# End of the program: batch 3's chain ahead of batch 2's experts, in another part of PSUM

## The edit

The steps of the last rounds stand in a table, `LATE`. The last row tile's four exponentials and maskings all stand in round 33, its sum over heads is made on VectorE alone, and its `mean_turned` uses the PSUM of the scores (`ML`), as batch 3's steps 0 to 4 do (`psum(b)`) in place of `TT`. Batch 3's steps come first in their rounds. Batch 2's experts are divided into single ones, one hidden and one output at a time, between batch 3's steps 0 to 3. Batch 3's feed-forward activations go to `big` in place of `shared`. The replacements of `TT` by `at_` in VectorE's steps and in the rest of TensorE's are left out below.

```diff
@@ -299,9 +299,9 @@
         def tails_at(g):
-            steps_ = [(b, g - NH * R * (b + 1) - NH + (b == B - 1)) for b in range(B)]
-            if g >= TILES + NH:
-                steps_ = steps_[::-1]
+            if g > TILES:
+                return LATE[g - TILES]
+            steps_ = [(b, g - NH * R * (b + 1) - NH) for b in range(B - 1)]
             return [(b, i) for b, i in steps_ if FIRST <= i <= LAST]
         def mean_at(g):
@@ -318,6 +318,31 @@
         FIRST, LAST = -1, 8
         HIDDEN = {4: (0, 1), 5: (2,), 6: (3, 4), 7: (5, 6, 7)}
         OUTPUTS = {5: (0, 1), 6: (2, 3), 7: (4, 5), 8: (6, 7)}
+        ADDED = dict(OUTPUTS)
+
+        BL = B - 2
+        HIDDEN_L = {4: (0, 1), 5: (2,), 6: (3,), 6.5: (4,), 7: (5,), 7.25: (6,), 7.5: (7,)}
+        OUTPUTS_L = {5: (0, 1), 6: (2,), 6.5: (3,), 7: (4,), 7.25: (5,), 7.5: (6,), 8: (7,)}
+        ADDED_L = {5: (0, 1), 6.5: (2, 3), 7.25: (4, 5), 8: (6, 7)}
+        LATE = {1: [(BL, 5)], 2: [(BL, 6), (B - 1, -1)], 3: [(B - 1, 0), (BL, 6.5)], 4: [(B - 1, 1), (BL, 7)],
+                5: [(B - 1, 2), (BL, 7.25)], 6: [(B - 1, 3), (BL, 7.5), (BL, 8)], 7: [(B - 1, 4)], 8: [(B - 1, 5)],
+                9: [(B - 1, 6)], 10: [(B - 1, 7)], 11: [(B - 1, 8)]}
+
+        def of(b, table, late):
+            return late if b == BL else table
+
+        def psum(b):
+
+            return S[:, 0:1024].rearrange("p (a n) -> p a n", a=2) if b == B - 1 else TT
+
+        ML = S[:, 1024:2048].rearrange("p (a n) -> p a n", a=2)
+
+        def mean_psum(t):
+            return ML if t == B * R - 1 else M
+
+        def ffn_hidden(b):
+
+            return big[:, 1024:1024 + FT * T].rearrange("p (f t) -> p f t", f=FT) if b == B - 1 else gT
         def queries_at(g):
@@ -513,7 +538,7 @@
                     pool.wait_ge(lnsum_ready, t)
                     pool.tensor_tensor(ebias[:, :], ngmax[:, :], lnsum[:, :], ALU.subtract).then_inc(ebias_ready, 1)
-                if 1 <= t <= B * R and k == 2:
+                if 1 <= t < B * R and k == 2:
                     su = s[:, (t - 1) % 2]
                     pool.wait_ge(masked_ready, NH * (t - 1) + 2)
@@ -702,28 +727,29 @@
                     act.wait_ge(aT_ps, 4 * t + g + 1)
                     w = min(4, GC - 4 * g)
                     rows_ = P if w == 4 else GL
-                    A(aT[0:rows_, 4 * g:4 * g + w, :], M[0:rows_, g % 2, 0:w * P].rearrange("p (g d) -> p g d", d=P),
+                    A(aT[0:rows_, 4 * g:4 * g + w, :], mean_psum(t)[0:rows_, g % 2, 0:w * P].rearrange("p (g d) -> p g d", d=P),
                       ACT.Copy).then_inc(aT_ready, 1)
             def context(t):
                 act.wait_ge(c_ps, t + 1)
                 if t >= 2 and t % R == 0:
                     act.wait_ge(film_ps, t // R)
-                A(cT[:, t % R * P:(t % R + 1) * P], M[:, 0, 0:P], ACT.Copy).then_inc(c_ready, 1)
+                A(cT[:, t % R * P:(t % R + 1) * P], mean_psum(t)[:, 0, 0:P], ACT.Copy).then_inc(c_ready, 1)
             def tail(b, i):
+                at_, gT_ = psum(b), ffn_hidden(b)
                 if i == 3:
                     act.wait_ge(n3T_ps, b + 1)
-                    A(hT[:, :], TT[:, 0, 0:T], ACT.Identity, scale=col("ffn_g"), bias=col("ffn_b")).then_inc(hT_ready, 1)
+                    A(hT[:, :], at_[:, 0, 0:T], ACT.Identity, scale=col("ffn_g"), bias=col("ffn_b")).then_inc(hT_ready, 1)
                     for f in range(FT):
                         act.wait_ge(h1_ps, FT // 2 * b + f // 2 + 1)
-                        A(gT[:, f, :], TT[:, 1 - f // 2, (f % 2) * T:(f % 2 + 1) * T], ACT.Gelu,
+                        A(gT_[:, f, :], at_[:, 1 - f // 2, (f % 2) * T:(f % 2 + 1) * T], ACT.Gelu,
                           bias=col("ffn_b1", f)).then_inc(gT_ready, 1)
                 if i == 4:
                     act.wait_ge(x2T_ps, b + 1)
-                    A(x2T[:, :], TT[:, 0, 0:T], ACT.Copy).then_inc(x2T_ready, 1)
-                for e in HIDDEN.get(i, ()):
+                    A(x2T[:, :], at_[:, 0, 0:T], ACT.Copy).then_inc(x2T_ready, 1)
+                for e in of(b, HIDDEN, HIDDEN_L).get(i, ()):
                     if e >= 2:
                         act.wait_ge(eo_ps, NE * b + e - 1)
                     for f in range(FT):
@@ -763,7 +789,7 @@
                     if k == 1:
                         exponents(t - 1, 0)
                         exponents(t - 1, 1)
-                    if k == 2:
+                    if k == (2 if t < B * R else 1):
                         exponents(t - 1, 2)
                         exponents(t - 1, 3)
                 if g + AHEAD < TILES and k == 2:
@@ -970,7 +996,10 @@
             def mean_turned(t):
-                if outs[0]:
+                at_ = mean_psum(t)
+                if t == B * R - 1:
+                    pe.wait_ge(s_ready, 2 * TILES)
+                elif outs[0]:
                     pe.wait_ge(eo_used, outs[0])
                 pe.wait_ge(added, 3 * (t + 1))
                 for g in range(4):
@@ -978,61 +1007,62 @@
                         pe.wait_ge(aT_ready, 4 * t + g - 1)
                     for i in range(4 * g, min(4 * g + 4, GC)):
                         w = P if i < GC - 1 else GL
-                        ins = nc.tensor.transpose(M[0:w, g % 2, (i % 4) * P:(i % 4 + 1) * P],
+                        ins = nc.tensor.transpose(at_[0:w, g % 2, (i % 4) * P:(i % 4 + 1) * P],
                                                   avg[:, i * P:i * P + w], ident[:, :])
                     ins.then_inc(aT_ps, 1)
                 pe.wait_ge(aT_ready, 4 * (t + 1))
                 for i in range(GC):
                     w = P if i < GC - 1 else GL
-                    ins = mm(M[:, 0, 0:P], V[0:w, i, :], aT[0:w, i, :], start=(i == 0), stop=(i == GC - 1))
+                    ins = mm(at_[:, 0, 0:P], V[0:w, i, :], aT[0:w, i, :], start=(i == 0), stop=(i == GC - 1))
                 ins.then_inc(c_ps, 1)
                 pe.wait_ge(c_ready, t + 1)
             def tail(b, i):
+                at_, gT_ = psum(b), ffn_hidden(b)
                 if i == 0:
                     if b == 0:
                         pe.wait_ge(kf_ready, 1)
                         pe.wait_ge(params_ready, 2)
-                    if b >= 1:
+                    if b >= 1 and b < B - 1:
                         pe.wait_ge(eg_ready, FT * NE * b)
                     for j, name in enumerate(("film_in", "film_out")):
                         for r in range(R):
-                            ins = mm(TT[:, j, r * T:(r + 1) * T], cT[:, r * P:(r + 1) * P], wt(name, 0, 2 * D), start=True, stop=True)
+                            ins = mm(at_[:, j, r * T:(r + 1) * T], cT[:, r * P:(r + 1) * P], wt(name, 0, 2 * D), start=True, stop=True)
                     ins.then_inc(film_ps, 1)
                 if i == 1:
...
@@ -1045,7 +1075,7 @@
                     for r in range(R):
                         ins = mm(M[:, 1, r * D:(r + 1) * D], wdT[:, r * P:(r + 1) * P], moe_b2[:, :], start=True, stop=True)
                     ins.then_inc(mb_ps, 1)
-                hidden, outputs = list(HIDDEN.get(i, ())), list(OUTPUTS.get(i, ()))
+                hidden, outputs = (list(of(b, *tables).get(i, ())) for tables in ((HIDDEN, HIDDEN_L), (OUTPUTS, OUTPUTS_L)))
                 while hidden or outputs:
                     if hidden:
                         expert_hidden(b, hidden.pop(0))
@@ -1059,6 +1089,8 @@
             def expert_hidden(b, e):
                 for f in range(FT):
+                    if e == 0 and f == 0 and b == B - 1:
+                        pe.wait_ge(eg_ready, FT * NE * b)
                     if e >= 1 and f % 2 == 0:
                         pe.wait_ge(eg_ready, FT * (NE * b + e - 1) + f + 2)
                     ins = mm(TT[:, f // 2, (f % 2) * T:(f % 2 + 1) * T], moe_w1[:, e, f, :], x2T[:, :],
@@ -1516,8 +1549,8 @@
                     dve.wait_ge(mb_ps, b + 1)
                     link(TTN(acc[:, :, :], M[:, 1, 0:T].rearrange("p (r d) -> p r d", r=R), acc[:, :, :], ALU.add))
-                if i in OUTPUTS:
-                    experts_added(b, OUTPUTS[i])
+                if i in of(b, ADDED, ADDED_L):
+                    experts_added(b, of(b, ADDED, ADDED_L)[i])
                 if i == LAST:
                     if b >= 1:
                         dve.wait_ge(out_stored, 16 * b)
@@ -1556,18 +1589,24 @@
                     if k == 1:
                         if g >= TILES:
                             summed(t - 1)
+                            for b, i in tails_at(g):
+                                tail(b, i)
                         masked(t - 1, 0)
                         masked(t - 1, 1)
-                    if k == 2:
+                    if k == (2 if t < B * R else 1):
                         masked(t - 1, 2)
                         masked(t - 1, 3)
-                        if t == B * R:
-
-                            for h in (2, 3):
-                                dve.wait_ge(masked_ready, NH * (t - 1) + h + 1)
```

(37 more changed lines are left out.)

## What the kernel has to compute

```python
x = layernorm(x + mamba(x))                                   # first third of the program
# cross attention of 4 x 256 text rows to 1601 vision rows, 4 heads
scores = einsum('bthd,bghd->bhtg', x@Wq, ctx@Wk) / sqrt(32)   # masked with -inf
topv, topi = top_k(scores, 32);  probs = softmax(topv)
attn_mean = zeros.at[topi].set(probs).mean(heads)             # B, 256, 1601
c = (attn_mean @ (ctx@Wv)) * text_mask
h = layernorm(x)*g_in + b_in
h = h*(1 + gate*scale_in(c)) + gate*shift_in(c)
y = irfft(rfft(h) * Kf)[:256] + h*D_skip                      # done with DFT matrices
y = y*(1 + gate*scale_out(c)) + gate*shift_out(c)
xt = x + y
xt = xt + gelu(layernorm(xt)@W1 + b1)@W2 + b2
x = layernorm(x + layernorm(xt))
# 8 experts, two per row by the router
w = two largest of softmax(x@router_w.T + router_b), normalised, else 0
out = sum_e w[:, e] * (gelu(x@w1[e].T + b1[e])@w2[e].T + b2[e])
return layernorm(x + out)                                     # 4, 256, 128
```

## The kernel as it stood

| | |
|---|---|
| time, median of 3 runs | 757.46 us (755.28 to 1237.95) |
| time of the profiled execution | 757.84 us |
| its span | 756.0 us |
| TensorE busy | 516.5 us (68%) |
| VectorE busy | 577.6 us (76%) |
| ScalarE busy | 419.1 us (55%) |
| GpSimd busy | 151.8 us (20%) |
| granted TensorE clock, mean | 0.829 of full speed |

### Profiler output for the unedited kernel

The page is one execution under the profiler, slowest core; times in us unless marked ns, Lnnn a source line. Parts: engine busy times, 40 slices in busy tenths (PEclk is TensorE's granted clock), DMA queues, the critical chain, the costliest instruction groups (busy, mean ns, idle before and its releaser), DMA issues.

```text
span 756.0 us, 8585 instructions
## 1 busy us (share of the span) xinstructions
PE 516.5 (68%) x2626; PEld 390.2 (52%) x2626; DVE 577.6 (76%) x1917; ACT 419.1 (55%) x692; POOL 151.8 (20%) x159
## 2 busy tenths in 40 slices
PE   2355757467577955674758879867978737695596
PEld 1234536355566522251635657635757636584386
DVE  2997897887879796979879888789898796655322
ACT  1849837246323454657366687476787564940162
POOL 1461025232010000403123013024023024100000
PEclk9658679878869975776795989998989968899689
DMA  8100000000024000000100000100000000000000
GB/s 251 55 0 1 0 0 2 0 1 0 1 94 169 1 0 1 0 2 0 34 0 0 2 1 0 41 1 1 1 0 1 9 0 2 0 1 8 0 1 7
DMA packets 6750, 13.07 MB, mean 17 GB/s; under 512 B 2237, under 2 KB 5418, under 8 KB 6314
## 3 DMA queue, kind: packets, MB, share of 16 engines
q1 hardware_dynamic: 6698, 12.48, 5.3%
HBM read 11.81 MB, written 0.52 MB: 16 GB/s over the span
## 4 chain that ended last, share of the span: by engine, by line
PE 37%; DVE 34%; ACT 16%; issue 9%; POOL 2%; DMA 1%; DVEq 0%; SPq 0%; POOLq 0%; ACTq 0%
PE M L1075 6%; PE TT L1064 6%; PE M L846 6%; DVE big L1433 5%; DVE cand L1357 5%; PE M L987 4%; DVE big L1174 3%; DVE big L1180 3%; DVE big L1167 3%; PE S L913 2%; ACT big L665 2%; DVE cand L1372 2%; PE TT L805 2%; ACT att L695 2%; DVE top L1376 1%
## 5 line engine op out<-in xcount | busy, mean ns | idle before, releaser
L913 PE MATMUL S<-ctxT,QT 97*128 97x512 f32 (+1 forms) x256 | 114.6, 598 | 45.1 <-ACT big L665 33.9
L1357 DVE MAX8 cand<-big 128x8 f32<-128x57 f32 (+1 forms) x896 | 126.7, 203 | 2.1 <-ACT big L665 2.1
L913 PEld LDWEIGHTS S<-ctxT,QT 97*128 97x128 f32 x256 | 54.0, 221 | 107.4 <-issue 62.7
L833 PE MATMUL S<-early,sel 96*128 96x256 bf16 x128 | 24.9, 339 | 76.3 <-DVEq L1182 52.7
L1064 PE MATMUL TT<-x2T,moe_w 128*128 128x256 f32 x256 | 68.9, 417 | 9.8 <-ACT shared L731 9.6
L846 PE MATMUL M<-big,ident 128*128 128x256 f32 x256 | 73.8, 453 | 1.6 <-DVE big L1180 1.6
L1174 DVE TENSOR_TENSOR_SCAN big<-big 128x1024 f32<-128x1024 f32 x32 | 72.5, 2308 | 3.0 <-ACT big L590 0.8
L1075 PE MATMUL M<-moe_w,shared 128*128 128x128 f32 x512 | 65.2, 286 | 10.8 <-DVEq L1534 10.1
L1433 DVE SCALAR_TENSOR_TENSOR big<-big,top,att 128x1601 f32<-128x1601 f32 x32 | 58.9, 1883 | 17.5 <-ACT att L695 15.8
L731 ACT ACTIVATE shared<-TT,cols 128x256 f32<-128x256 f32 x128 | 52.2, 472 | 36.1 <-PE TT L1064 35.6
L1075 PEld LDWEIGHTS M<-moe_w,shared 128*128 128x128 f32 x512 | 63.5, 200 | 14.3 <-issue 11.5
(11 more groups left out here) (263 smaller groups left out, 956.7 us busy)
## 6 DMA issues: line engine op xcount, KB each, us to landing
moe_w<-in_moe_w SPq DMA_DIRECT2D x2, 2048.0 KB
ctxT<-in_ctxT SPq DMA_DIRECT2D x4, 600.4 KB
wts<-in_wts SPq DMA_DIRECT2D x1, 1444.0 KB, 8.1
dft<-in_dft SPq DMA_DIRECT2D x1, 768.0 KB, 10.6
rows<-in_rows SPq DMA_DIRECT2D x1, 644.5 KB, 10.8
xs_<-in_x SPq DMA_DIRECT2D x1, 512.0 KB, 4.4
V<-in_conv SPq DMA_DIRECT2D x1, 512.0 KB, 9.1
idft<-in_idft SPq DMA_DIRECT2D x1, 512.0 KB, 12.0
```

The lines of the kernel that those rows point to most:

```text
L913: mm(S[:, 512 * q:512 * q + w], QT[:, k, r * P:(r + 1) * P], ctxT[:, b % 2, 512 * q:512 * q + w], start=True, stop=True).then_inc(s_ps, 1)
L1357: link(nc.vector.max(cand[:, g % 2, q, :], s[:, t % 2, k, q * SEG:end]), q == NSEG - 1)
```

## Timing with the edit

New time over old: 0.9748, so faster.

The changed kernel takes 736.94 us (median of 4 runs, 734.84 to 740.30) against 757.67 us (4 runs). The ratio to the kernel before is 0.9748, with a 95% interval of 0.9701 to 0.9795: faster by 2.5%, 19 us by the ratio. One run of the kernel before took 1237.95 us and is left out of the ratio. The profiled execution took 734.84 us, its span is 732.7 us.

A forecast was written before the change was run, and what follows sets the result against it. The prediction took the serial chain of the last batch to bound the program's end. Gains of 11 us (transposes) + 2 + 1 us (clock), with the fills netting to nothing, made 14 us: 743.5 us, range 738 to 750 us.

The forecast's parts named there:

- First step: Last row tile: sum over heads 3.9 us sooner, no wait behind batch 2's experts; transposes at 664 us, 11 us earlier.
- Second step: Between batch 3's steps: moved experts stick out by 3 us, batch 2's last outputs and layernorm give as much back.
- Third step: Batch 3: fill keeps TensorE's clock up; 2 us from first feed-forward matmuls, 1 us from first 24 hidden matmuls.
- the clock term: Gain forecast from TensorE's higher clock in batch 3: 2 us in the first feed-forward layer, 1 us in hidden matmuls.
- The way to no gain that was named: TensorE idles during the four heads, clock stays low through the chain, 3.5 us fills take 7; 760 us, no separate chance.

## Afterwards

### Why the gain came, and was larger than forecast

**The main cause.** The last row tile's transposes no longer queue behind batch 2's experts. TensorE takes its work in order, and the sum over heads waited from 666.2 to 674.81 us for hidden layers and outputs that nothing at the end depended on so early; now it waits for 0.5 us (657.50 to 658.03). With those experts put back in front of the transposes, and all else of the change kept, the kernel took 760.22 us (ratio 1.0067 to before), and the transposes came 16.9 us later. With the new order but the old two rounds for the last heads it took 742.30 us, and its trace ends 12.1 us sooner than the trace before, measured from the transpose of batch 2's x2, the last point that all kernels share. From that point the change gained 18.8 us: 8.1 us of queueing in front of the transposes, 4.2 us by an earlier sum, 5.2 us by TensorE's clock, which the moved experts keep up, and 1.3 us in the rest.

**First step: the transposes come 11 us earlier.** Right, 12.2 us measured: 4.2 us by an earlier sum (3.9 forecast) and 8.1 us by less queueing (the forecast left 1.7 us between sum and transposes, where 0.5 us were). The sum was put at two maskings and three adds behind the first two, and so it came.

**Second step: the moved experts, which fill TensorE's gaps, stick out by 3 us, and batch 2's last outputs and layernorm give 3 us back.** The mechanism was right, the net of 0 somewhat too dear: the stretch from the context to the feed-forward block got 1.0 us shorter, 18.1 to 17.1. The fills' net price there is 0.7 us, as making them almost empty shows. This net holds what they save by the clock, so the 3 us themselves were not measured.

**Third step: TensorE's clock.** The mechanism was right, and one term was mis-sized. The feed-forward stretch was to give 2 us, and gave 2.0. Batch 3's first three hidden layers were to give 1 us, and the stretch from its x2 to the first outputs gave 3.2. This is the term that was too small: the forecast took 1 us off the 8.49 us of the hidden layers. With the full clock they take 5.95 us together with their gelus, 2.5 us less, and x2's transposes and the router's matmuls in front of them 0.46 and 0.61 us in place of 0.70 and 1.02, which is the other 0.65 us. Idle matmuls alone, put into the kernel before, gave 5.2 us on these two stretches, and taking the fill out of the changed kernel cost about as much (5.6 us with less work).

**The sum.** Forecast 11 + 2 + 1 = 14 us; measured by the stretches 12.2 + 0.2 + 1.0 + 2.0 + 3.2 + 0.1 = 18.7 us, 18.8 before rounding. The largest part of the difference is the clock term, 2.2 us; the first two steps add 1.2 and 1.0. The median of 736.94 us is 1.1 us below the range's lower end of 738 us; the ratio, put on the 757.46 us from which the forecast started, gives 738.4 us, just inside. A change of over 2%, which had a chance of 0.40, is what came.

**The way to no gain that was named**, a clock that falls while TensorE waits for the four heads and then stays low, half happened. TensorE idled for 9.17 us, and the 8 matmuls behind it took 3.75 us, at 1.2 GHz (granted clock 0.52 from 652.4 to 656.2 us). But the output behind them took 1.96 us for 16, at full clock again, before the transposes began. So it cost at most the 0.5 us by which the transposes came behind the sum. It cost more where nothing stood in front: where the last heads took two rounds, the transposes came straight after 5.21 us of idling, and from them to the context it was 9.2 us in place of 6.3.

**Grouping the last four heads** belongs to the cause only together with the order. On top of the new order it is worth 6.7 us. With the experts still in front, the kernel with it was no faster than the kernel before. What it does: two table loads of 1.28 us are gone, one of them and one layer's four gelus from between the exponentials, GpSimd's add of 3.02 us is gone, and VectorE's work for batch 2 (router weights and two sums) no longer stands between the maskings. The kernel before:

```profile
653.04 3.02 POOL L522 TENSOR_TENSOR avg<-big 128x1601 f32<-128x1601 f32 x1 [6.46 <-DVE big L1433]
...
653.27 2.80 DVE L1509 TENSOR_TENSOR wtop<-wtop 128x2 f32<-128x2 f32 x1
...
654.96 3.15 ACT L695 ACTIVATE att<-big,ebias 128x1601 f32<-128x1601 f32 x2
...
658.09 0.61 DVE L1531 SCALAR_TENSOR_TENSOR acc<-M,wd,acc 128x128 f32<-128x128 f32 x2
...
658.85 3.68 DVE L1433 SCALAR_TENSOR_TENSOR big<-big,top,att 128x1601 f32<-128x1601 f32 x2
```

The last two maskings start 5.9 us behind the end of the first two, at 658.85 us. The third head's exponentials ended at about 656.6 us, half of the pair; VectorE was busy for batch 2 until 658.70 us. So the wait that ended last was VectorE's own queue, and 2.6 us of it was one operation on 2 columns that took 2.80 us beside GpSimd's add and takes 0.17 us alone. In the changed kernel this work is done at 644.68 us, before the first masking, and the four maskings follow each other.

Not separated: how much of the earlier sum is due to the table loads, how much to VectorE's new order and how much to moving the add to VectorE, and whether batch 3's own PSUM has a price of its own. The new order needs it, and no run is without it.

### What to carry to other kernels

In the last rounds of a program, put the tile that the final chain waits for ahead of independent work on the engine that takes both in order, and divide that work into pieces that fit the waits between the chain's steps. The pieces are nearly free, and they can pay for more than themselves where they keep TensorE's clock up. (Undivided experts between the steps were not tried.) To read it in a trace, look for a queueing time between a result and its first use (8.6 us in the kernel before), and for a falling granted clock in a stretch with little work.

### What the hardware showed beyond the expected

- Less work was slower. With some 16 us of matmuls taken out of the fill the changed kernel took 743.87 us (ratio 0.9835 to before) and not 736.94 (0.9748), and with 10.7 us of idle matmuls added the kernel before took 748.40 us and not 756.02 (0.9902). The granted clock says why: 0.63 to 0.73 without a fill, 1.00 with real or idle work in the gaps.
- A VectorE operation on two columns takes 0.17 us alone, and took 2.80 us (another on four columns 3.01 us) while GpSimd added two 128 x 1601 tiles in 3.02 us; the two ended within 0.1 us of each other. Not every operation is held: a reciprocal of the same two columns, which has one input, took 0.17 us at 653.07 us in the kernel before, beside such an add.
- Between exponentials and gelus ScalarE loads a table in 1.28 us. The Trainium skill, "ScalarE: Activation LUTs", What ACT_TABLE_LOAD costs, gives 1283 ns, and the trace agrees; it adds a drain of about 1380 ns to each switch, and here the last exponential ends at 650.23 us, the load starts at 650.25 and ends at 651.53, and the first gelu starts at 651.55. The measurement decides: a switch costs 1.3 us here.
